# Three reordered places in a single-core cross-attention kernel: weight-block cuts, the first low parts of the y stage and of the scores, and the loads of the third scores

## The chip, the cores and the metric

The kernel runs on one core of one Trainium2 chip. The metric is the device time of one execution in microseconds (us). TensorE (PE) multiplies, VectorE (DVE) and ScalarE (ACT) do the elementwise work, GpSimd (POOL) does almost nothing here, and SyncE (SP) issues nearly all DMAs.

## What is computed

There are 16 batches; x is 256 x 1024 and the memory ctx is 256 x 512 in each.

```python
memory_proj = jnp.einsum('bme,de->bmd', memory, W_mem)
scores = jnp.einsum('bnd,bmd->bnm', hidden_states, memory_proj) / jnp.sqrt(jnp.float32(D))
attn = jax.nn.softmax(scores, axis=-1)
memory_context = jnp.einsum('bnm,bmd->bnd', attn, memory_proj)
gate_input = jnp.concatenate([hidden_states, memory_context], axis=-1)
gate = jax.nn.sigmoid(jnp.einsum('bnf,df->bnd', gate_input, W_gate) + b_gate)
fused = hidden_states + gate * memory_context
return _rmsnorm(fused, norm_w)
```

## The kernel before

Products are taken by a scheme with seven block products in place of eight (N_PROD, P7 = 7), and each operand is split into a high part (a copy of ScalarE into a rounded type) and a low part (raw minus high, a subtraction of VectorE). A product is then three matmuls: high x high, high x low and low x high. So every operand tile is first cut by ScalarE (`..._cut_high`), then by VectorE (`..._cut`), and only then read by TensorE.

Every engine has a program of its own, written out by hand; semaphores tie them together. An engine does its instructions strictly in the order in which they are written, so an instruction that waits holds back all that stand behind it on that engine. The stages are, in order:

1. The fold: a product of the two weights (k), stored to DRAM as k_spill.
2. The gx stage: 16 blocks x0 to x15 (one per batch), seven products each. In products 0 to 6 of block b, VectorE empties the banks with gx_out(b, i) (L840), makes the sums of the next x (x_sums) and cuts x four products ahead (x_cut, XH = 4). ScalarE makes the high parts (x_cut_high). In blocks 1 to 12 one weight block of the last stage is cut beside it: SP loads it (load_wp), VectorE takes no, one or two sums (wp_sums, L871), ScalarE cuts the high part (wp_cut_high, L530), VectorE the low part (wp_cut, L884), and SP stores both (store_wp). Two of the twelve blocks (T2 of each weight, in x5 and x11) need two sums.
3. The y stage: eight steps s (two batches each), seven products i. VectorE adds banks into y with y_add(s, i) for i = 1, 4, 5; ScalarE copies with y_copy; TensorE's product 3 of a step waits for the first y_add of the step, and product 6 for the second. In the last step scores(0) follow product 3, and turn_probs(0) follows product 5. yt and ct are the operands of the scores.
4. The passes b = 0 to 15 (mem_gate): in each, seven products of two halves (memory and gate), the scores of the pass after the next, turn_probs(b + 1) ahead of product 5, and context(b + 1) ahead of product 6. ScalarE empties banks with mem_copy(b, i), VectorE with mem_add and z_out. TensorE's product 5 of pass b waits for mem_copy(b, 3).

yt and ct have one buffer each. yt_raw and ct_raw may be loaded again when the scores that read them are done (s_mm). SP's program issues the loads and stores one by one, on one DMA queue, with waits in between: in particular the stores of the last y step (store_y(SB - 1)) are followed by the loads of zb and norm, then by a wait for the landing of all y stores (L421), because xrow is loaded where y stood.

Of the kernel before, what the change touches and what calls it, by code (L numbers as in the profile page):

```python
# [27 lines left out]
def build(nc, xt, x, ct, c, wn, wq_src, wt, g1, g2, b_gate, norm_w, out):  # L28
    B = x.shape[0]
# [4 lines left out]
    SB = B // 2  # L34
    SCALE = 1.0 / float(D) ** 0.5
    DMA = 16
    P7 = N_PROD

    with ExitStack() as ctx:
# [39 lines left out]
        XH = 4  # L79
# [172 lines left out]
        N_WP = len(wp_blocks)  # L252
# [29 lines left out]
        def _(sp):  # L282
# [114 lines left out]
                    for m in range(2):  # L397
                        sp.dma_start(wb0_raw[m][:, :, :], (wt, kd)[m][:, 0:2, HALF[0]]).then_inc(wb0_in[m], DMA)

            def load_scores(b):  # L400

                sp.wait_ge(s_mm, b)
                sp.dma_start(yt_raw[:, :, :], yd[b]).then_inc(yt_in, DMA)
                sp.dma_start(ct_raw[:, :, :], ct[b]).then_inc(ct_in, DMA)


            load_wb_high(1)
            load_scores(1)
            load_wb_high(2)
            sp.dma_start(zb[0][:, :, :], zd[0]).then_inc(zb_in[0], DMA)  # L410
            for i in range(3, P7):
                load_wb_high(i)
            sp.wait_ge(t_mm, 2)
            sp.dma_start(c_raw[:, :, :], c[1]).then_inc(c_in, DMA)
            load_scores(2)
            store_y(SB - 1)
            sp.dma_start(zb[1][:, :, :], zd[1]).then_inc(zb_in[1], DMA)
            sp.dma_start(norm[:, :], norm_w.rearrange("(a d) -> a d", a=1).to_broadcast((PART, D))
# [3 lines left out]
            for nb in range(NB):  # L422
                sp.dma_start(xrow[:, nb, :], x[0][:, nb, :]).then_inc(xrow_in[nb], DMA)
            for b in range(B):
                if 1 <= b < B - 2:
                    load_scores(b + 2)
                if b >= 1:
                    for nb in range(NB):
                        sp.wait_ge(row_done, 2 * b - 1 + nb)
                        sp.dma_start(out[b - 1][:, nb, :], xrow[:, nb, :]).then_inc(out_done[nb], DMA)  # L430
                    if b + 1 < B:
                        sp.dma_start(zb[(b + 1) % 2][:, :, :], zd[b + 1]).then_inc(zb_in[(b + 1) % 2], DMA)
                    for nb in range(NB if b + 1 < B else 0):
                        sp.wait_ge(out_done[nb], DMA * b)
                        sp.dma_start(xrow[:, nb, :], x[b][:, nb, :]).then_inc(xrow_in[nb], DMA)
                if b == B - 2:
                    sp.wait_ge(s_mm, B)
                    sp.dma_start(xlast[:, :, :], x[B - 1]).then_inc(xlast_in, DMA)
                if b + 2 < B:
                    sp.wait_ge(t_mm, 2 * (b + 2))  # L440
                    sp.dma_start(c_raw[:, :, :], c[b + 2]).then_inc(c_in, DMA)
# [48 lines left out]
        def _(act):  # L490
# [65 lines left out]
            g1_cut_high(T4)  # L556
            for n in range(XH, GX_LAST):
                x_cut_high(n)
                if P7 <= n - XH < P7 * (N_WP + 1) and (n - XH) % P7 == 5:
                    wp_cut_high((n - XH) // P7 - 1)  # L560


# [143 lines left out]
            for b in range(B):  # L706
                if b >= 1:
                    tanh(b - 1, 1)
                mem_copy(b, 0)
                if b >= 1:  # L710
                    square(b - 1, 0)
                    square(b - 1, 1)
                if b + 1 < B:
                    exps(b + 1)
                    if b >= 1:
                        c_cut_high(b + 1)
                else:
                    tanh_quarter(0)
                mem_copy(b, 2)
                if b == 0:  # L720
                    c_cut_high(1)
                elif b + 2 < B:
                    yt_cut_high(b + 2)
                mem_copy(b, 3)
                if b == 0:
                    yt_cut_high(2)
                if b + 2 < B:
                    ct_cut_high(b + 2)
                if b + 1 < B:
                    at_cut_high(b + 1)  # L730
                    tanh(b, 0)
                    t_cuts_high(b + 1)
                    mem_copy(b, 6)
                else:
                    square_quarter(0)
                    tanh_quarter(1)
                    square_quarter(1)
                    tanh_quarter(2)
                    tanh_quarter(3)
                    square_quarter(2)  # L740
                    square_quarter(3)
# [3 lines left out]
        def _(dve):  # L745
# [211 lines left out]
            for n in range(GX_LAST):  # L957
                b, i = n // P7, n % P7
                gx_out(b, i)
                if b == 0:  # L960
                    if i == 0:
                        g1_cut(B22)
                    elif i == 2:
                        g1_cut(T4)
                if b + 1 < B:
                    if i == (1 if b == 0 else 2):
                        x_sums(b + 1, 0)
                        x_sums(b + 1, 1)
                    elif i in (3, 4):
                        x_sums(b + 1, i - 1)  # L970
                if n + XH < GX_LAST:
                    x_cut(n + XH)
                if 1 <= b <= N_WP:

                    sums = WP_SUMS[wp_blocks[b - 1][1]]
                    if i == 5:
                        for j in range(sums):
                            wp_sums(b - 1, j)
                    elif i == 6:
                        wp_cut(b - 1)  # L980
                if b == B - 1:

                    if i == 1:
                        y_sums(0, 0)
                        y_sums(0, 1)
                    elif i == 2:
                        y_sums(0, 2)
                        ws_sums(S1)
                    elif i == 3:
                        ws_sums(S2)  # L990
                    elif i == 4:
                        ws_sums(S3)
                        y_cut(0)
                    elif i == 5:
                        ws_sums(S4)
                        y_cut(1)
            y_cut(2)
            ws_cut(0)
            ws_cut(1)
            y_cut(3)  # L1000

            def wb0_cut(m):
                dve.wait_ge(wb0_high, m + 1)
# [62 lines left out]
            for s in range(SB):  # L1066
                for i in range(P7):
                    n = P7 * s + i
                    if i in (1, 4, 5):
                        y_add(s, i)  # L1070
                    if s + 1 < SB:
                        if i == 3:
                            y_sums(s + 1, 0)
                            y_sums(s + 1, 1)
                        elif i == 4:
                            y_sums(s + 1, 2)
                    if i == (0 if s >= 1 else 1):
                        y_sums(s, 3)
                    if n == 1:
                        ws_cut(2)  # L1080
                    if n == P7 * (SB - 1) + 1:
                        yt_cut(0)
                        ct_cut(0)
                    if 1 <= n < Y_LAST - YH:
                        y_cut(n + YH)
                    if n == 1:
                        ws_cut(3)
                    if s == 2 and i in (2, 6):
                        wb0_cut(i == 6)
                    if s == SB - 1:  # L1090
                        if i == 3:
                            maxima(0)
                            probs(0)
                        elif i == 4:
                            c_cut(0)
                        elif i == 5:
                            at_cut(0)
                            yt_cut(1)
                            ct_cut(1)
# [66 lines left out]
            for b in range(B):  # L1166
                if 1 <= b < B - 1:
                    fuse(b - 1, 1)
                z_out(b, 0)
                if b == B - 1:  # L1170
                    fuse(b - 1, 1)
                mem_add(b, 1)
                z_out(b, 1)
                if b + 1 < B:
                    maxima(b + 1)
                if b >= 1:
                    scale_rows(b - 1, 0)
                if b + 1 < B:
                    probs(b + 1)
                z_out(b, 2)  # L1180
                if b >= 1:
                    scale_rows(b - 1, 1)
                z_out(b, 3)
                if b + 1 < B:
                    c_cut(b + 1)
                if 1 <= b < B - 2:
                    yt_cut(b + 2)
                if b == B - 1:
                    fuse_quarter(0)
                mem_add(b, 4)  # L1190
                z_out(b, 4)
                if b + 1 < B:
                    at_cut(b + 1)
                if b == 0:
                    yt_cut(2)
                if b + 2 < B:
                    ct_cut(b + 2)
                mem_add(b, 5)
                if b == B - 1:
                    fuse_quarter(1)  # L1200
                z_out(b, 5)
                if b + 1 < B:
                    t_first(b + 1)
                    z_out(b, 6)
                    fuse(b, 0)
                    t_second(b + 1)
# [245 lines left out]
```

## Time and profile before

| | |
|---|---|
| median of three runs | 933.41 us (932.96 to 933.55) |
| the profiled execution | 933.55 us, span 931.7 us |
| mean granted clock of TensorE | 0.997 |
| TensorE busy | 921.0 us (99%) |
| VectorE busy | 742.1 us (80%) |
| ScalarE busy | 419.6 us (45%) |
| DMA moved | 187.51 MB |

The span goes from the first to the last instruction of the profiled execution; its own time is 1.85 us longer. The gx stage begins at about 50 us, the y stage at 356, the passes at 526. A matmul's end is modelled and it overlaps the next one, so the distance from one start to the next is the one to read. An engine's idle time is named with what ended it.

### The profile page before, as it was taken

The numbers are of one execution on the slowest core, as the hardware profiler recorded it, in microseconds if no ns is written. First come the engines' busy times: TensorE is split into PE (matmuls) and PEld (weight loads), VectorE is DVE, ScalarE is ACT, GpSimd is POOL, SyncE is SP. The second block draws the span as 40 slices with busy tenths as digits, with TensorE's granted clock in tenths as the row PEclk, the third lists the DMA queues.
The fourth block names the chain that finished last, engine by engine and source line by source line (L and its number), as shares of the span: only waits on it lengthen the run. The fifth ranks groups of instructions, "written<-read, shape, count | busy, mean of one in ns | idle before, by whom it ended". The sixth has DMA issues, their size and how long they took to land.

```text
span 931.7 us, 13154 instructions
## 1 busy us (share of the span) xinstructions
PE 921.0 (99%) x5084; PEld 804.3 (86%) x5084; DVE 742.1 (80%) x1013; ACT 419.6 (45%) x652; POOL 53.9 (6%) x74
## 2 busy tenths in 40 slices
PE   9999999999999999999999999999999999999996
PEld 8878888888888889999999988888888888888884
DVE  5986677776777679877777689888889888988887
ACT  5442222322223225454445456555555656555553
POOL 0000000000000000000000011001111111111002
PEclk9999999999999999999999999999999999999998
DMA  9434567465665745456666945655555454545552
GB/s 353 174 128 159 204 217 257 164 231 190 214 241 195 255 159 173 146 196 233 217 231 232 389 181 199 203 204 204 200 184 196 168 173 182 168 175 183 203 181 91
DMA packets 45806, 187.51 MB, mean 201 GB/s; under 512 B 4656, under 2 KB 6704, under 8 KB 36656
## 3 DMA queue, kind: packets, MB, share of 16 engines
q1 hardware_dynamic: 45456, 186.14, 56.4%
q8 instruction: 41, 0.67, 0.3%
q10 hardware_dynamic: 288, 0.52, 0.2%
q14 instruction: 21, 0.17, 0.1%
HBM read 130.02 MB, written 56.62 MB: 200 GB/s over the span
## 4 chain that ended last, share of the span: by engine, by line
PE 92%; DVE 4%; DMA 1%; issue 1%; ACT 1%; SPq 1%; POOL 0%; DVEq 0%; POOLq 0%
PE psum L1222 30%; PE psum L1224 30%; PE psum L1223 30%; DMA g_raw<-in_g 1%; DVE g_l L747 1%; PE psum L1304 1%; DVE wn_l L747 0%; DVE z L858 0%; SPq L285 0%; DVE g_raw L775 0%; DVE g_raw L792 0%; DVE g_raw L781 0%; DVE g_raw L787 0%; DVE k_out L868 0%; SPq L290 0%
## 5 line engine op out<-in xcount | busy, mean ns | idle before, releaser
L1222 PE MATMUL psum<-g1h,xh 128*128 128x512 f32 x448 | 174.7, 390 | 0.5 <-ACT k_out L492 0.2
L1223 PE MATMUL psum<-g_l,xh 128*128 128x512 f32 x448 | 174.3, 389 | 0.0
L1222 PEld LDWEIGHTS psum<-g1h,xh 128*128 128x128 f32 x448 | 84.1, 188 | 19.6 <-issue 2.3
L1224 PE MATMUL psum<-g1h,xs_l 128*128 128x512 f32 x256 | 99.6, 389 | 0.0
L1223 PEld LDWEIGHTS psum<-g_l,xh 128*128 128x128 f32 x448 | 84.1, 188 | 17.5
L492 ACT ACTIVATE xh<-xs_raw 128x512 fp32r<-128x512 f32 x64 | 40.3, 632 | 119.0 <-PE psum L1224 119.0
L1123 DVE TENSOR_TENSOR zb<-psum,zb 128x512 f32<-128x512 f32 x112 | 76.8, 686 | 15.8 <-PE psum L1224 15.7
L1224 PE MATMUL psum<-g1h,xsum_l 128*128 128x512 f32 x192 | 74.8, 389 | 0.0
L858 DVE TENSOR_TENSOR z<-psum,bias 128x512 f32<-128x512 f32 x64 | 44.2, 690 | 36.3 <-PE psum L1224 36.3
L1222 PE MATMUL psum<-yh,ws_h 128*128 128x256 f32 x256 | 72.4, 283 | 0.0
L1224 PE MATMUL psum<-yh,ws_l 128*128 128x256 f32 x256 | 72.4, 283 | 0.0
L463 POOL TENSOR_TENSOR stat<-stat 128x1 f32<-128x1 f32 x30 | 19.7, 658 | 860.2 <-ACT zb L690 860.2
L492 ACT ACTIVATE xh<-xsum_raw 128x512 fp32r<-128x512 f32 x48 | 30.1, 628 | 79.8 <-PE psum L1224 74.3
L858 DVE TENSOR_TENSOR z<-psum,z 128x512 f32<-128x512 f32 x48 | 33.2, 691 | 37.7 <-PE psum L1224 37.7
L1224 PEld LDWEIGHTS psum<-g1h,xs_l 128*128 128x128 f32 x256 | 48.0, 188 | 9.9
L685 ACT ACTIVATE zb<-zb 128x1024 f32<-128x1024 f32 x30 | 31.7, 1055 | 50.8 <-DVE zb L1123 50.8
L1222 PE MATMUL psum<-yh,wn_h 128*128 128x256 f32 x192 | 54.4, 283 | 0.0
L1224 PE MATMUL psum<-yh,wn_l 128*128 128x256 f32 x192 | 54.3, 283 | 0.0
L690 ACT ACTIVATE zb<-xrow 128x1024 f32<-128x1024 f32 x30 | 31.8, 1061 | 44.7 <-DVE xrow L1134 44.7
L1222 PEld LDWEIGHTS psum<-yh,ws_h 128*128 128x128 f32 x256 | 49.2, 192 | 0.0
L1224 PEld LDWEIGHTS psum<-yh,ws_l 128*128 128x128 f32 x256 | 49.2, 192 | 0.0
L747 DVE TENSOR_TENSOR t_l<-t_full,th 128x256 fp32r<-128x256 f32 x48 | 20.2, 422 | 32.4 <-ACT th L492 32.4
(174 smaller groups left out, 2570.3 us busy)
## 6 DMA issues: line engine op xcount, KB each, us to landing
xs_raw<-in_xt SPq DMA_DIRECT2D x16, 1024.0 KB, 4.8
z_spill<-z SPq DMA_DIRECT2D x16, 1024.0 KB, 7.8
zb<-z_spill SPq DMA_DIRECT2D x16, 1024.0 KB, 7.1
xrow<-in_x SPq DMA_DIRECT2D x30, 512.0 KB, 6.5
out<-xrow SPq DMA_DIRECT2D x30, 512.0 KB, 3.9
xb_raw<-in_xt SPq DMA_DIRECT2D x8, 1024.0 KB, 8.6
xa_raw<-in_xt SPq DMA_DIRECT2D x8, 1024.0 KB, 5.0
y_spill<-y SPq DMA_DIRECT2D x16, 512.0 KB, 9.7
```

The costliest lines, as they stand in the source:

```text
L463: pool.tensor_tensor(guarded[:, nb:nb + 1], meansq[:, nb:nb + 1], eps, ALU.add).then_inc(guarded_done, 1)
L492: return nc.scalar.activation(dst, src, ACT.Copy)
L685: nc.scalar.activation(zb[b % 2][:, nb, :], zb[b % 2][:, nb, :], ACT.Tanh, scale=0.5).then_inc(tanh_done, 1)
L690: nc.scalar.activation(zb[b % 2][:, nb, :], xrow[:, nb, :], ACT.Square, scale=SCALE, accum_out=meansq[:, nb:nb + 1]).then_inc(sq_done, 1)
L747: return nc.vector.tensor_tensor(dst, src, high.bitcast(F32), ALU.subtract)
L858: nc.vector.tensor_tensor(dst, bank(bk), more, ALU.add).then_inc(gx_z, 1)
L1123: nc.vector.tensor_tensor(dst, bank(bk), dst, ALU.add).then_inc(z_done, 1)
L1222: nc.tensor.matmul(tile, ah, mh, start=start, stop=False, skip_group_check=True)
L1223: nc.tensor.matmul(tile, ah, ml, start=False, stop=False, skip_group_check=True)
L1224: return nc.tensor.matmul(tile, al, mh, start=False, stop=stop, skip_group_check=True)
L1304: last = nc.tensor.transpose(psum[:, 5, N * mb + PART * nb:N * mb + PART * nb + PART], prob[:, nb, PART * mb:PART * mb + PART], ident[:, :])
```

## The change

Three places are written in another order. No operation is added or taken away.

- In the gx stage the wp block is cut one product earlier: sums at products 3 and 4 (were both at 5), high part behind x's cut of product 4 (was 5), low part at product 5 (was 6).
- In the y stage, on VectorE: y_sums(0, 3) and the third ws cut now stand ahead of y_add(0, 1). In the last step yt_cut(0) and ct_cut(0) stand behind the y cuts of products 1 and 2; both stood ahead of the y cut of product 1.
- The loads of the scores of pass 2: SP issues them behind the y stores, zb, norm and xrow; they stood ahead of these. ScalarE's cut of yt for them stands ahead of mem_copy(0, 3), was behind it; VectorE's yt cut stands ahead of mem_add(0, 4), was behind at_cut(1). With that pass 0 has the order that passes 1 to 13 had already.

```diff
@@ SP
-            load_scores(1)
+            sp.wait_ge(s_mm, 1)
+            sp.wait_ge(y_stored[0], 2 * DMA)
+            sp.dma_start(yt_raw[:, :, :], yd[1]).then_inc(yt_in, DMA)
+            sp.dma_start(ct_raw[:, :, :], ct[1]).then_inc(ct_in, DMA)
...
-            load_scores(2)
             store_y(SB - 1)
...
             for b in range(B):
-                if 1 <= b < B - 2:
-                    load_scores(b + 2)
+                if b + 2 < B:
+                    sp.wait_ge(s_mm, b + 2)
+                    sp.dma_start(yt_raw[:, :, :], yd[b + 2]).then_inc(yt_in, DMA)
+                    sp.dma_start(ct_raw[:, :, :], ct[b + 2]).then_inc(ct_in, DMA)
@@ ACT
-                if P7 <= n - XH < P7 * (N_WP + 1) and (n - XH) % P7 == 5:
+                if P7 <= n - XH < P7 * (N_WP + 1) and (n - XH) % P7 == 4:
                     wp_cut_high((n - XH) // P7 - 1)
...
                     c_cut_high(1)
-                elif b + 2 < B:
+                if b + 2 < B:
                     yt_cut_high(b + 2)
                 mem_copy(b, 3)
-                if b == 0:
-                    yt_cut_high(2)
@@ DVE
-                    if i == 5:
-                        for j in range(sums):
-                            wp_sums(b - 1, j)
-                    elif i == 6:
+                    if i == 3 and sums == 2:
+                        wp_sums(b - 1, 0)
+                    elif i == 4 and sums >= 1:
+                        wp_sums(b - 1, sums - 1)
+                    elif i == 5:
                         wp_cut(b - 1)
...
             y_cut(3)
+            y_sums(0, 3)
...
-                    if i == (0 if s >= 1 else 1):
+                    if s >= 1 and i == 0:
                         y_sums(s, 3)
-                    if n == 1:
-                        ws_cut(2)
-                    if n == P7 * (SB - 1) + 1:
-                        yt_cut(0)
-                        ct_cut(0)
                     if 1 <= n < Y_LAST - YH:
                         y_cut(n + YH)
-                    if n == 1:
-                        ws_cut(3)
+                    if s == 0 and i < 2:
+                        ws_cut(2 + i)
...
+                        if i == 1:
+                            yt_cut(0)
+                        elif i == 2:
+                            ct_cut(0)
...
-                if 1 <= b < B - 2:
+                if b + 2 < B:
                     yt_cut(b + 2)
...
-                if b == 0:
-                    yt_cut(2)
```

In the programs of the engines this reads as follows at the three places. First VectorE at the start of the y stage; y_160 is the y of step 0 (the row is y_add(0, 1)), xb_raw<-xb_raw is y_sums(0, 3). Before:

```order
L747 TENSOR_TENSOR ws_l<-ws_raw,ws_h 128x1024 [waits ws_high]
L747 TENSOR_TENSOR yt_0_l<-yt_0_raw,yh_157 128x1024 [waits y_high]
L955 TENSOR_TENSOR y_160<-psum,y_160 128x512 [waits y_copied,y_mm]
L906 TENSOR_TENSOR xb_raw<-xb_raw 128x1024
L747 TENSOR_TENSOR ws_l<-ws_raw,ws_h 128x1024 [waits ws_high]
```

After:

```order
L743 TENSOR_TENSOR ws_l<-ws_raw,ws_h 128x1024 [waits ws_high]
L743 TENSOR_TENSOR yt_0_l<-yt_0_raw,yh_157 128x1024 [waits y_high]
L902 TENSOR_TENSOR xb_raw<-xb_raw 128x1024
L743 TENSOR_TENSOR ws_l<-ws_raw,ws_h 128x1024 [waits ws_high]
L951 TENSOR_TENSOR y_160<-psum,y_160 128x512 [waits y_copied,y_mm]
```

The y_add has moved behind two full-size steps. Second, VectorE in the last step of the y stage; the row of y_161 is y_add(7, 1), yt_l and ct_l are the low parts for scores(0), the xb_l rows are y_cut(53) and y_cut(54). Before:

```order
L955 TENSOR_TENSOR y_161<-psum,y_161 128x512 [waits y_copied,y_mm]
L747 TENSOR_TENSOR yt_l<-yt_raw,yt_h 128x1024 [waits yt_high]
L747 TENSOR_TENSOR ct_l<-ct_raw,ct_h 128x1024 [waits ct_high]
L747 TENSOR_TENSOR xb_l<-xb_raw,yh_159 128x1024 [waits y_high]
L747 TENSOR_TENSOR xb_l<-xb_raw,yh_157 128x1024 [waits y_sum,y_high]
```

After:

```order
L951 TENSOR_TENSOR y_161<-psum,y_161 128x512 [waits y_copied,y_mm]
L743 TENSOR_TENSOR xb_l<-xb_raw,yh_159 128x1024 [waits y_high]
L743 TENSOR_TENSOR yt_l<-yt_raw,yt_h 128x1024 [waits yt_high]
L743 TENSOR_TENSOR xb_l<-xb_raw,yh_157 128x1024 [waits y_sum,y_high]
L743 TENSOR_TENSOR ct_l<-ct_raw,ct_h 128x1024 [waits ct_high]
```

The low part of ct has moved behind y_cut(54). Third, SP between the last weight load and the loop over the passes; y_161 is stored by store_y(7), zb_213 is zb of pass 1. Before:

```order
L414 DMA c_raw<-in_c 128x1024 [waits t_mm]
L403 DMA yt_raw<-y_spill 128x1024 [waits s_mm]
L404 DMA ct_raw<-in_ct 128x1024
L382 DMA y_spill<-y_161 128x1024 [waits y_added,y_copied]
L382 DMA y_spill<-y_161 128x1024
L417 DMA zb_213<-z_spill 128x2048
L418 DMA norm<-in_norm_w 128x1024
L423 DMA xrow<-in_x 128x1024 [waits y1_stored,y0_stored]
```

After:

```order
L411 DMA c_raw<-in_c 128x1024 [waits t_mm]
L382 DMA y_spill<-y_161 128x1024 [waits y_added,y_copied]
L382 DMA y_spill<-y_161 128x1024
L413 DMA zb_213<-z_spill 128x2048
L414 DMA norm<-in_norm_w 128x1024
L419 DMA xrow<-in_x 128x1024 [waits y1_stored,y0_stored]
L419 DMA xrow<-in_x 128x1024
L423 DMA yt_raw<-y_spill 128x1024 [waits s_mm]
L424 DMA ct_raw<-in_ct 128x1024
```

The loads of yt and ct have moved behind six DMAs and behind SP's wait for the y stores. At the same place ScalarE's rows (mem is mem_copy(0, 2) and then mem_copy(0, 3)) are, before:

```order
L492 ACTIVATE mem<-psum 128x512 [waits mem_mm]
L492 ACTIVATE c_h<-c_raw 128x1024 [waits c_in]
L492 ACTIVATE mem<-psum 128x512 [waits mem_mm]
L492 ACTIVATE yt_h<-yt_raw 128x1024 [waits yt_in]
L492 ACTIVATE ct_h<-ct_raw 128x1024 [waits ct_in]
```

After:

```order
L490 ACTIVATE mem<-psum 128x512 [waits mem_mm]
L490 ACTIVATE c_h<-c_raw 128x1024 [waits c_in]
L490 ACTIVATE yt_h<-yt_raw 128x1024 [waits yt_in]
L490 ACTIVATE mem<-psum 128x512 [waits mem_mm]
L490 ACTIVATE ct_h<-ct_raw 128x1024 [waits ct_in]
```

The cut of yt, with its wait for the load, now stands ahead of mem_copy(0, 3).

## Rows read from the trace of the kernel before

**Rows 1.** The page's part 1, busy time, share of the span and instructions.

```profile
PE 921.0 (99%) x5084; PEld 804.3 (86%) x5084; DVE 742.1 (80%) x1013; ACT 419.6 (45%) x652; POOL 53.9 (6%) x74
```

**Rows 2.** Timeline of VectorE, block x5 to x6: start, length, what, [idle before].

```profile
165.11 1.23 DVE L878 TENSOR_TENSOR wp_other<-wp_raw,wp_third 128x1024 f32<-128x1024 f32 x1
...
168.04 0.69 DVE L747 TENSOR_TENSOR xsum_l<-xsum_raw,xh 128x512 fp32r<-128x512 f32 x1 [1.10 <-ACT xh L492]
...
169.78 0.68 DVE L858 TENSOR_TENSOR z<-psum,bias 128x512 f32<-128x512 f32 x1
```

**Rows 3.** Timeline of TensorE, x6, from product 1 to product 2.

```profile
170.19 0.39 PE L1224 MATMUL psum<-g1h,xs_l 128*128 128x512 f32 x1
170.61 0.47 PE L1222 MATMUL psum<-g1h,xh 128*128 128x512 f32 x1
```

**Rows 4.** Timeline of VectorE, start of the y stage.

```profile
361.28 1.22 DVE L747 TENSOR_TENSOR yt_l<-yt_raw,yh 128x1024 fp32r<-128x1024 f32 x1
362.42 0.69 DVE L955 TENSOR_TENSOR y<-psum,y 128x512 f32<-128x512 f32 x1
363.02 1.22 DVE L906 TENSOR_TENSOR xb_raw<-xb_raw 128x1024 f32<-128x1024 f32 x1
364.15 1.22 DVE L747 TENSOR_TENSOR ws_l<-ws_raw,ws_h 128x1024 fp32r<-128x1024 f32 x1
```

**Rows 5.** Timelines of TensorE: y product 3, scores(0), product 5 of pass 0.

```profile
364.83 0.28 PE L1222 MATMUL psum<-yh,ws_h 128*128 128x256 f32 x1
...
508.83 0.28 PE L1222 MATMUL psum<-ct_h,yt_h 128*128 128x256 f32 x1
...
540.53 0.48 PE L1222 MATMUL psum<-wb_5h,th 128*128 128x512 f32 x1
```

**Rows 6.** Timeline of VectorE, last step of the y stage.

```profile
505.01 1.22 DVE L747 TENSOR_TENSOR ct_l<-ct_raw,ct_h 128x1024 fp32r<-128x1024 f32 x1
...
507.73 1.23 DVE L747 TENSOR_TENSOR xb_l<-xb_raw,yh 128x1024 fp32r<-128x1024 f32 x1 [0.36 <-ACT yh L492]
```

**Rows 7.** Timeline of SP's DMA issues, 523 to 541 us.

```profile
523.86 0.33 SPq L414 DMA_DIRECT2D c_raw<-in_c  x1
526.74 0.32 SPq L403 DMA_DIRECT2D yt_raw<-y_spill  x1
...
527.71 0.85 SPq L382 DMA_DIRECT2D y_spill<-y  x2
...
540.14 0.82 SPq L423 DMA_DIRECT2D xrow<-in_x  x2
```

**Rows 8.** DMA view by issue, KB, us to landing; xrow's min/median/max; last, yt at 511.9.

```profile
c_raw<-in_c SPq DMA_DIRECT2D x1, 512.0 KB, 10.9
...
yt_raw<-y_spill SPq DMA_DIRECT2D x1, 512.0 KB, 9.6
ct_raw<-in_ct SPq DMA_DIRECT2D x1, 512.0 KB, 10.6
...
DMA to landing us min/median/max: 4.9/5.4/5.8
...
yt_raw<-y_spill SPq DMA_DIRECT2D x1, 512.0 KB, 3.9
```

**Rows 9.** Timeline of ScalarE, pass 0.

```profile
536.29 0.60 ACT L492 ACTIVATE mem<-psum 128x512 f32<-128x512 f32 x1
536.78 1.05 ACT L492 ACTIVATE yt_h<-yt_raw 128x1024 fp32r<-128x1024 f32 x1
537.75 1.06 ACT L492 ACTIVATE ct_h<-ct_raw 128x1024 fp32r<-128x1024 f32 x1
```

**Rows 10.** By stretch: us, PE busy (matmuls), granted clock, DMA share, GB/s.

```profile
1.40:4.80 3.40, 3.34 (x16) 1.00 0.83 268
...
922.90:926.40 3.50, 0.00 (x0) 1.00 0.00 0
926.60:931.70 5.10, 0.00 (x0) 0.50 0.53 206
```

More of the change, by code:

```diff
@@ L398, in _ @@
                         sp.dma_start(wb0_raw[m][:, :, :], (wt, kd)[m][:, 0:2, HALF[0]]).then_inc(wb0_in[m], DMA)
[L400 to L404, printed above, removed]
             load_wb_high(1)
-            load_scores(1)
+            sp.wait_ge(s_mm, 1)
+            sp.wait_ge(y_stored[0], 2 * DMA)
+            sp.dma_start(yt_raw[:, :, :], yd[1]).then_inc(yt_in, DMA)
+            sp.dma_start(ct_raw[:, :, :], ct[1]).then_inc(ct_in, DMA)
             load_wb_high(2)
@@ L1090, in _ @@
                     if s == SB - 1:
-                        if i == 3:
+                        if i == 1:
+                            yt_cut(0)
+                        elif i == 2:
+                            ct_cut(0)
+                        elif i == 3:
                             maxima(0)
```

## Prediction

> **What bounds the kernel now.** I read the page first, then the timeline of TensorE, then that of the engines that feed it. TensorE is busy for 921.0 of 931.7 us [rows 1]; what is left is the start before its first transpose and the tail behind its last matmul. In between its matmuls start at even steps, 0.23 us apart for 512 columns and 0.12 for 256, and the busy engines beside it only matter where one of them makes it late. So a change of order can win no more than the few short gaps that stand in that stream, and it can lose any amount: whatever delays TensorE once is never caught up. I therefore went through each moved instruction and asked for the TensorE product that waits for it, and by how much it was early.
>
> **Part 1, the wp block cut one product earlier (L559, L976 to L980).** Two of the twelve weight blocks need two sums. In block x5 both stand in a row at VectorE's product 5, the second at 165.11; ScalarE's cut of x waits behind the wp cut, so VectorE's next low part starts only at 168.04 after 1.10 us idle, and the evacuation that frees the bank runs at 169.78 [rows 2]. TensorE, whose last start is 170.19, should go on at 170.42 and goes on at 170.61, and the first matmul then takes 0.47 instead of 0.39 us [rows 3]: 0.20 + 0.08 = 0.28 us. The pattern stands twice (x5 and x11). After the change one sum stands at product 3, one at 4, the cut at 5. Counted from the end of product 3 with 0.6 us for a half-size and 1.14 for a full-size step (the start-to-start distances in [rows 4]), the work of products 3 and 4 is 2.9 us each against a product's 2.72, ScalarE ends the wp cut at 7.2 and the following x cut at 7.7, VectorE is done with the wp cut at 9.5, and the evacuation of the next block's product 0 runs at 10.9, when its data comes. TensorE wants it at 13.6. The two waits go: **-0.56 us**. Its stores and loads start earlier by some 3 us and nobody has waited for them. The other ten blocks have one sum or none and stay early.
>
> **Part 2, the start of the y stage.** Here VectorE is behind. After the cut at 361.28 it does y_add(0, 1) at 362.42, then the sum y_sums(0, 3) at 363.02 and the first ws cut at 364.15 [rows 4]. TensorE's product 3 waits for that y_add (its bank is the one that y_add empties) and starts at 364.83 [rows 5]; it is 1.7 us early now. The change puts y_sums and the ws cut, 2 x 1.14 us, ahead of it: it starts at 362.42 + 2.27 = 364.69, ends 0.69 later at 365.38, and TensorE goes on 0.15 behind an end on VectorE (170.46 to 170.61 in [rows 2, 3]), with the 0.08 of a restart. 365.53 - 364.83 + 0.08 = **+0.78 us**. The work up to y_cut(5) is the same, so nothing else comes later.
>
> **Part 3, the cuts of the first scores.** Before, yt_cut(0) and ct_cut(0) run ahead of y_cut(53), the latter at 505.01, and scores(0) follows on TensorE at 508.83 [rows 5, 6], with 2.6 us to spare. After, ct_cut(0) stands behind y_cut(54), and that one waits for ScalarE: it starts at 507.73, just behind the copy that TensorE's own progress releases [rows 6]. It can't move. So ct_cut(0) runs from 507.73 + 1.14 = 508.87 to 510.09, and scores(0) goes on at 510.24 instead of 508.83: 1.41 + 0.08 = **+1.48 us**. The softmax and turn_probs(0) behind it shift as a whole, as do the loads that SP sends when the scores are done.
>
> **Part 4, the loads of scores 2.** This is the large one. SP issues c_raw at 523.86, yt and ct of pass 2 at 526.74, the two y stores behind them, then zb and norm, and then waits until the stores have landed: the xrow loads go out at 540.14 [rows 7]. The queue is full all this time: c lands 10.9 us after its issue (534.8), yt 9.6 (536.3), ct 10.6 after 527.1 (537.7), and the second xrow 5.8 after 540.5 (546.3) [rows 7, 8]. Everything lands in the order of issue. From the stores' landing (540.1) to that of the last xrow (546.3) zb (twice the size), norm and xrow take 6.2 us, 1.24 per 512 KB.
> The change takes yt and ct out from between c and the stores and sends them behind xrow. The 2.9 us that they took (534.8 to 537.7) are won by all behind: stores landed at 537.2, xrow issued then, xrow landed at 543.4, yt issued at 538.1 and landed 1.6 later (as 534.8 to 536.3) at **544.9**, ct at 546.3.
> At the same time ScalarE's cut of yt moves from behind mem_copy(0, 3) to ahead of it. Before, the copy runs at 536.29 and the cut at 536.78 [rows 9]. After, ScalarE is free at 536.3, stands still until 544.9, cuts (the next starts 0.97 later, as 536.78 to 537.75 [rows 9]), and the copy runs from 545.9 to 546.5. TensorE's product 5 of pass 0 needs exactly this copy; it starts at 540.53 now [rows 5] and would start at 546.7: **+6.2 us**. Behind the waiting cut on ScalarE stand the copy, ct's cut, at_h and tanh; on VectorE yt's low part, mem_add(0, 4), z_out(0, 4) and at_cut(1). These need 2.8 us after 546.5 (at_h ends at 548.0, at_cut at 549.3), product 5 keeps TensorE until 549.5, so context(1) finds them ready, by 0.2 us, and no second wait follows. From pass 1 on the order is the old one.
>
> **The clock.** After TensorE's last matmul the granted clock stays full until 926.4 and stands at 0.50, 1.2 GHz, from 926.6 on, some 3.6 us after its end [rows 10]. A stop of 6.2 us in pass 0 is longer. At the kernel's start, sixteen transposes take the first 3.4 us [rows 10], 0.21 us each; their speed doubles after that. If TensorE comes back at half rate and stays there as long, half of 3.4 us is lost: **+1.7 us**. The bounds are 0 (it stays up, or rises at once) and 3.4 (twice as long). I take 1.7.
> The Trainium skill says the same in its page "TensorE: Matmul & The Clock Gate", section "HAM oscillation — how this bites in real kernels": a wait for data that is long enough sends the clock to half, and the matmuls behind it start cold. Without it the sum would be 1.7 us lower.
>
> **Sum** against the profiled execution's own 933.55 (span 931.7 and 1.85 around it; the median of the runs is 933.41): -0.56 + 0.78 + 1.48 + 6.2 + 1.7 = +9.6, so **943.1**.
>
> **Rivals.**
> - *The clock doesn't fall.* 933.55 + 7.9 = 941.4. For it: the one fall that the trace shows came at the end, and where within a stop it comes can vary. Against: 6.2 is well over 3.6.
> - *The loads overtake.* On an idle queue yt landed 3.9 us after its issue [rows 8]. If the moved one did so, it would be there at 542.0, TensorE would lose 3.3 instead of 6.2, and the clock might hold: 938.5. Against: here each load lands behind all that was issued before it. The skill's page "DMA: Bandwidth & Descriptors", section "Queues, rings and completion order", says that a later transfer may complete before an earlier one; the trace doesn't show it for transfers of this size.
> - *No wait in pass 0: not slower.* If the y stores, issued at 524.2 now, were served ahead of the weight loads that fill the queue, they would land by 528 to 530, yt would follow some 5 us on, and ScalarE would find it. It decides at 538.8: with yt landed by then the copy still ends before TensorE needs it. The time is 933.55 - 0.56 + 0.78 + 1.48 = 935.2, within 0.2%. Against: the queue has served in order up to there.
> - *A second wait.* context(1) has 0.2 us to spare by my sum. If zb or xrow come slower, or at_cut(1) ends after product 5, another 0.5 to 3 us are lost: 944 to 946.
> - *The parts do only what the gaps say* (parts 2 to 4 all hidden): 933.0, no change. That needs three separate mistakes.
>
> **How the numbers follow.** As forecast, clock falling: 0.63. No fall: 0.15. Overtaking: 0.05. Second wait or a longer cold stretch: 0.08. No wait in pass 0, or parts 2 and 3 hidden besides: 0.06. The rest, 0.03, is spread. The range reaches from just under the case without the fall to the forecast with most of a longer cold stretch: 940.6 to 945.2. About 0.2% (1.9 us) is what a measurement of this kernel can tell from no change: faster 0.01, same 0.06, slower 0.93.
>
> **What would show it.** In the profile after: TensorE's starts at x6 and x12 product 2 without a gap; waits of TensorE for VectorE of about 0.7 us at the y stage's product 3 and 1.4 us before scores(0); one for ScalarE of about 6 us in pass 0, with SP's yt issue behind xrow, some 12 us after the first product of the pass starts; a slice with a granted clock under full behind it. Wrong it is if ScalarE's yt cut finds its data without idling, if yt lands ahead of xrow, if the clock stays at full, or if a wait stands in a later pass.

## The result and the profile after

The changed kernel takes 948.26 us (median of four runs, 946.97 to 948.86) against 933.35 before; the ratio is 1.0158, 95% interval 1.0141 to 1.0176. The profiled execution took 949.02 us with a span of 947.2. The forecast was 943.1 with a range of 940.6 to 945.2: the direction was right, the loss was 14.9 us and not 9.6, and one term had the wrong sign.

The page's busy line, the answer to [rows 1]:

```profile
PE 924.4 (98%) x5084; PEld 807.1 (85%) x5084; DVE 741.7 (78%) x1013; ACT 420.0 (44%) x652; POOL 53.9 (6%) x74
```

The work is the same, TensorE is busy 3.4 us longer for the same 5084 matmuls, and the span is 15.5 us longer, so about 12 us are waits. The view of TensorE's waits of the kernel after (us in total, times, longest) names them. It counts from the modelled end of the last matmul; counted from start to start, as in the account below, a wait comes out 0.15 to 0.25 us longer.

```profile
PE psum L1217 <- ACT mem L490: 7.3, 1, 7.3
PE psum L1217 <- DVE z L854: 3.4, 2, 1.9
PE psum L1228 <- POOL ident L455: 1.5, 1, 1.5
PE psum L1217 <- DVE ct_l L743: 1.2, 1, 1.2
PE psum L1217 <- DVE y L951: 0.6, 1, 0.6
```

Three of the four new waits were forecast. The second line was not: it is part 1, which was to win 0.56 us.

**Part 1.** Timeline of VectorE in block x5 of the kernel after, the place of [rows 2]:

```profile
157.99 0.68 DVE L743 TENSOR_TENSOR xs_l<-xs_raw,xh 128x512 fp32r<-128x512 f32 x1
162.15 1.22 DVE L877 TENSOR_TENSOR wp_raw<-wp_raw,wp_other 128x1024 f32<-128x1024 f32 x1 [3.48 <-DMA wp_third<-in_wt]
163.29 0.68 DVE L854 TENSOR_TENSOR z<-psum,z 128x512 f32<-128x512 f32 x1
```

The first sum now waits 3.48 us for a load, and behind it stands the evacuation that TensorE's product 6 needs. On TensorE:

```profile
161.79 0.39 PE L1219 MATMUL psum<-g1h,xsum_l 128*128 128x512 f32 x1
164.12 0.47 PE L1217 MATMUL psum<-g1h,xh 128*128 128x512 f32 x1 [1.95 <-DVE z L854]
```

Why the load is late stands in SP's issues:

```profile
145.89 0.34 SPq L345 DMA_DIRECT2D xs_raw<-in_xt  x1
147.07 0.33 SPq L338 DMA_DIRECT2D wb_high_spill<-wp_h  x1
...
154.58 0.38 SPq L333 DMA_DIRECT2D wp_raw<-in_wt  x1
...
155.52 0.47 SPq L333 DMA_DIRECT2D wp_third<-in_wt  x1
```

The stores go out earlier as forecast (147.07, against 149.52 before), but they stand behind the load of x in the queue, and the next loads must wait for their landing. The second store lands 7.1 us after its issue, against 3.6 in the kernel before. The load of x, the row ahead of the stores, is slower too. Its landing, after and then before:

```profile
xs_raw<-in_xt SPq DMA_DIRECT2D x1, 1024.0 KB, 6.2
xs_raw<-in_xt SPq DMA_DIRECT2D x1, 1024.0 KB, 4.8
```

So the loads of the tiles leave at 154.58, where they left at 153.51. The third tile lands at 162.1; the first sum waits for all three tiles, and VectorE was free for it at 158.7.

**Parts 2 and 3** came as forecast. VectorE and TensorE at the start of the y stage, the answer to [rows 4] and the first of [rows 5]:

```profile
366.63 1.22 DVE L743 TENSOR_TENSOR ws_l<-ws_raw,ws_h 128x1024 fp32r<-128x1024 f32 x1
367.77 0.69 DVE L951 TENSOR_TENSOR y<-psum,y 128x512 f32<-128x512 f32 x1
...
368.60 0.35 PE L1217 MATMUL psum<-yh,ws_h 128*128 128x256 f32 x1 [0.56 <-DVE y L951]
```

and ahead of scores(0), the answer to [rows 6]:

```profile
511.56 1.23 DVE L743 TENSOR_TENSOR xb_l<-xb_raw,yh 128x1024 fp32r<-128x1024 f32 x1 [0.45 <-ACT yh L490]
512.70 1.22 DVE L743 TENSOR_TENSOR ct_l<-ct_raw,ct_h 128x1024 fp32r<-128x1024 f32 x1
...
514.07 0.36 PE L1217 MATMUL psum<-ct_h,yt_h 128*128 128x256 f32 x1 [1.25 <-DVE ct_l L743]
```

**Part 4.** SP's issues in the kernel after, the answer to [rows 7]; by now everything is 5.3 us later than before:

```profile
529.16 0.33 SPq L411 DMA_DIRECT2D c_raw<-in_c  x1
529.59 0.85 SPq L382 DMA_DIRECT2D y_spill<-y  x2
...
543.77 0.81 SPq L419 DMA_DIRECT2D xrow<-in_x  x2
544.62 0.43 SPq L423 DMA_DIRECT2D yt_raw<-y_spill  x1
```

ScalarE, the answer to [rows 9], and TensorE's product 5 of pass 0:

```profile
541.19 1.06 ACT L490 ACTIVATE c_h<-c_raw 128x1024 fp32r<-128x1024 f32 x1 [0.64 <-DMA c_raw<-in_c]
551.70 1.06 ACT L490 ACTIVATE yt_h<-yt_raw 128x1024 fp32r<-128x1024 f32 x1 [9.44 <-DMA yt_raw<-y_spill]
552.66 0.58 ACT L490 ACTIVATE mem<-psum 128x512 f32<-128x512 f32 x1
...
553.38 0.76 PE L1217 MATMUL psum<-wb_5h,th 128*128 128x512 f32 x1 [7.30 <-ACT mem L490]
553.94 0.63 PE L1218 MATMUL psum<-wb_5l,th 128*128 128x512 f32 x1
```

The matmuls behind the wait take 0.63 us instead of 0.39, and start 0.43 us apart instead of 0.23. By stretch (us, PE busy, granted clock, DMA share, GB/s), as in [rows 10]:

```profile
545.50:548.70 3.20, 0.58 (x5) 1.00 0.92 326
548.90:553.30 4.40, 0.00 (x0) 0.50 0.48 192
553.40:559.00 5.60, 5.60 (x14) 0.50 0.00 0
559.10:561.80 2.70, 2.70 (x24) 1.00 0.03 6
```

The clock fell to 1.2 GHz during the wait and came back 5.6 us into the work behind it.

**The account.** I set each product's start in the kernel after against its start before; the difference grows only at a few places:

| place | loss, us | forecast |
|---|---|---|
| up to x0 product 5 | -0.2 | 0 |
| x5 and x11 product 6 (less the old waits of 0.3 each) | +3.3 | -0.56 |
| y product 3 | +0.8 | +0.78 |
| scores(0) | +1.5 | +1.48 |
| pass 0, wait | +7.5 | +6.2 |
| pass 0, half clock | +2.6 | +1.7 |
| sum | +15.5 | +9.6 |

### The profile page after: what moved, and what is told of

Read it like the earlier page. It is cut to its first block, busy times and chain, and to the rows that moved or that the text cites. A ratio compares the mean times of both kernels' runs of the same rounds, so it can differ in the third digit from the quotient of the medians.

```text
span 947.2 us, 13155 instructions
## 1 busy us (share of the span) xinstructions
PE 924.4 (98%) x5084; PEld 807.1 (85%) x5084; DVE 741.7 (78%) x1013; ACT 420.0 (44%) x652; POOL 53.9 (6%) x74
## 4 chain that ended last, share of the span: by engine, by line
PE 88%; DMA 5%; DVE 4%; issue 1%; ACT 1%; SPq 0%; POOL 0%; DVEq 0%; POOLq 0%; ACTq 0%
PE psum L1217 29%; PE psum L1218 29%; PE psum L1219 29%; DMA wb_low_spill<-wp_l 1%; DMA y_spill<-y 1%; DMA yt_raw<-y_spill 1%; DMA wp_third<-in_wt 1%; PE psum L1299 1%; DMA wp_third<-k_spill 1%; PE psum L1228 1%; PE psum L1243 1%; DVE z L854 0%; DVE ws_l L743 0%; DVE wp_raw L877 0%; DVE yt_l L743 0%
```

## The experiments

All but the last are edits of the kernel before; "as in the change" means the lines of the diff above. Medians, with the ratio to the kernel before and its interval.

### Each part alone

Part 1 alone (the ACT and DVE lines on wp).

```diff
-                if P7 <= n - XH < P7 * (N_WP + 1) and (n - XH) % P7 == 5:
+                if P7 <= n - XH < P7 * (N_WP + 1) and (n - XH) % P7 == 4:
...
-                    if i == 5:
-                        for j in range(sums):
-                            wp_sums(b - 1, j)
-                    elif i == 6:
+                    if i == 3 and sums == 2:
+                        wp_sums(b - 1, 0)
+                    elif i == 4 and sums >= 1:
+                        wp_sums(b - 1, sums - 1)
+                    elif i == 5:
                         wp_cut(b - 1)
```

> Only part 1 of the change: the weight blocks are cut one product earlier, the rest as before. My theory after the result: in x5 and x11 the first sum now waits for the third tile's load, since the load can't start before the store of the block ahead has landed. Expected: first sum about 6 us behind the end of product 3, a wait of TensorE for VectorE of 1.9 and 1.5 us ahead of product 6 of x5 and x11, the two waits of before (0.28 each) gone, and 933.4 + 3.3 = 936.7 us. Rival, the term of the prediction: -0.56 us, 932.8, with the sums finding their data.

Measured: 940.72 us (939.32 to 941.57), ratio 1.0079 (1.0064 to 1.0094). The mechanism holds, but the expected 936.7 was missed by 4.0 us: part 1 costs 7.3 us alone, more than twice the 3.3 that it costs in the whole change. The stretches of TensorE show why (us, PE busy, granted clock, DMA share, GB/s):

```profile
160.00:164.60 4.60, 2.57 (x12) 1.00 0.78 309
164.80:168.10 3.30, 3.30 (x9) 0.50 0.03 7
168.30:172.00 3.70, 3.70 (x18) 1.00 0.49 126
```

```profile
162.18 0.39 PE L1225 MATMUL psum<-g1h,xsum_l 128*128 128x512 f32 x1
164.60 0.64 PE L1223 MATMUL psum<-g1h,xh 128*128 128x512 f32 x1 [2.04 <-DVE z L858]
...
283.42 0.47 PE L1223 MATMUL psum<-g1h,xh 128*128 128x512 f32 x1 [2.71 <-DVE z L858]
```

Counted from start to start TensorE waits 2.2 us in x5 and 2.9 us in x11. Behind each of the two waits the clock goes to half for 3.4 us, which costs 1.7. In the profile of the whole change, with waits of 2.1 and 1.6 us, it did not. Waits 5.1, clock 3.4, less 0.6 for the old waits: 7.9 us in this profile, which took 941.49. The clock doesn't fall twice in every execution: the two of 941.5 and 941.6 us had a mean granted clock of 0.994 and 0.993, the two of 939.3 and 940.0 us one of 0.996, nearer to the 0.997 of the kernel before.

Parts 2 and 3 alone (the DVE lines of the y stage).

```diff
             y_cut(3)
+            y_sums(0, 3)
...
-                    if i == (0 if s >= 1 else 1):
+                    if s >= 1 and i == 0:
                         y_sums(s, 3)
-                    if n == 1:
-                        ws_cut(2)
-                    if n == P7 * (SB - 1) + 1:
-                        yt_cut(0)
-                        ct_cut(0)
...
-                    if n == 1:
-                        ws_cut(3)
+                    if s == 0 and i < 2:
+                        ws_cut(2 + i)
...
+                        if i == 1:
+                            yt_cut(0)
+                        elif i == 2:
+                            ct_cut(0)
```

> Only parts 2 and 3: y_sums and the ws cut ahead of y_add(0, 1), and yt_cut(0), ct_cut(0) behind the y cuts in the last y step. Expected by the prediction's terms 0.78 + 1.48: 933.4 + 2.3 = 935.7 us, with two waits of TensorE for VectorE of 0.6 to 0.7 us at the y stage's product 3 and 1.2 to 1.4 ahead of scores(0), and no other. Rival: the delay of the y stage shifts it against its loads and a further wait appears or one of the two is given back.

Measured: 935.70 us (935.42 to 935.99), ratio 1.0025 (1.0014 to 1.0035): +2.3 us, as the terms said, and two waits in its trace (1.2 for ct_l, 0.5 for y). Nothing else moved.

Part 4 alone (SP's loads and the cuts of yt).

```diff
             sp.dma_start(c_raw[:, :, :], c[1]).then_inc(c_in, DMA)
-            load_scores(2)
             store_y(SB - 1)
...
-                if 1 <= b < B - 2:
+                if b + 2 < B:
                     load_scores(b + 2)
@@ ACT
-                elif b + 2 < B:
+                if b + 2 < B:
                     yt_cut_high(b + 2)
                 mem_copy(b, 3)
-                if b == 0:
-                    yt_cut_high(2)
@@ DVE
-                if 1 <= b < B - 2:
+                if b + 2 < B:
                     yt_cut(b + 2)
...
-                if b == 0:
-                    yt_cut(2)
```

> Only part 4: the loads of the scores of pass 2 behind the y stores, zb, norm and xrow, and ScalarE's and VectorE's cut of yt ahead of mem_copy(0, 3) and mem_add(0, 4). Expected: TensorE waits 7.5 us for mem_copy(0, 3) as in the whole change, the clock stands at half for 5 to 6 us of the matmuls behind it (2.6 us), 933.4 + 10.1 = 943.5 us. Rival: the wait is the 6.2 us of the prediction and the extra 1.3 came from the shift by the other parts; then 942.2.

Measured: 943.17 us (942.81 to 943.29), ratio 1.0106 (1.0089 to 1.0122): +9.8 us. The rival falls: the wait in pass 0 is long without the other parts too.

```profile
546.53 1.06 ACT L491 ACTIVATE yt_h<-yt_raw 128x1024 fp32r<-128x1024 f32 x1 [9.95 <-DMA yt_raw<-y_spill]
```

yt is there at 546.5, where the prediction had 544.9. c was 0.7 us late already (11.9 us after its issue at 523.6), the second xrow 2.0 (6.8 instead of 5.8 us after its issue at 538.5). That c is late is no accident of this execution. In all seven profiles in which the y stores are issued directly behind c it lands 11.5 to 12.0 us after its issue; in the seven in which the loads of yt and ct stand between, 10.4 to 11.3. The prediction had left c at 10.9.

The same kernel in one more execution, profiled too:

> Placeholder run of part 4 alone, one look at the spread of its wait: the wait of TensorE for mem_copy(0, 3) between 7.3 and 7.9 us, half clock for 3.4 to 6.8 us around it, 942.5 to 943.5 us.

Measured: 943.48 us. TensorE's wait is 7.3 us (7.7 in the first), and the clock is at half for 10.2 us, 5.1 of them behind the wait. The expectation had at most 6.8; the first profile has 6.8, 4.1 of them behind the wait. So the wait and the cost of the clock each move by about half a microsecond between executions of one kernel.

### Which half of part 4

SP's half alone: the loads late, all cuts as before (the first two hunks of the diff above).

> Only SP's half of part 4: the loads of yt and ct of pass 2 come late, the cuts stay where they were, behind mem_copy(0, 3). If the cut's place is what hurts: product 5 of pass 0 starts on time and the time is near 933.4 to 935. If the late load is what hurts wherever the cut stands: ScalarE's at_h still stands behind both cuts, so context(1) waits until ct has landed, its cut (1.0), at_h (0.6) and at_l (0.7) are done: 7 to 8 us, with the clock's fall, and 943 to 945 us. I expect the second.

Measured: 942.19 us (941.81 to 942.60), ratio 1.0096 (1.0081 to 1.0111). The copy runs on time now, at 536.35, and ScalarE's at_h is late instead:

```profile
545.68 1.06 ACT L491 ACTIVATE yt_h<-yt_raw 128x1024 fp32r<-128x1024 f32 x1 [8.74 <-DMA yt_raw<-y_spill]
546.92 1.06 ACT L491 ACTIVATE ct_h<-ct_raw 128x1024 fp32r<-128x1024 f32 x1 [0.19 <-DMA ct_raw<-in_ct]
547.89 0.58 ACT L491 ACTIVATE at_h<-psum 128x512 fp32r<-128x512 f32 x1
```

The wait has moved from product 5 to context(1), 5.9 us long, and the half clock behind it costs 2.4. The expected 7 to 8 us of wait were too much, and the time lies 0.8 us under the expected 943 to 945, but it is far from the 933.4 to 935 of the other case.

The cuts' half alone: the cuts ahead of mem_copy(0, 3) and mem_add(0, 4), SP as before.

> The other half of part 4: the cuts of yt stand ahead of mem_copy(0, 3) and mem_add(0, 4), as in the change, but SP's loads stay where they were. yt lands at 536.3, when ScalarE is free, so the copy is 1.0 us later and ends at 537.9, 2.6 us ahead of TensorE's product 5. Expected 933.4 us, no wait in pass 0. If the cut's place cost anything by itself, a wait for mem_copy(0, 3) would show.

Measured: 933.47 us (933.22 to 933.69), ratio 1.0000 (0.9990 to 1.0009). ScalarE:

```profile
536.92 1.06 ACT L492 ACTIVATE yt_h<-yt_raw 128x1024 fp32r<-128x1024 f32 x1 [0.95 <-DMA yt_raw<-y_spill]
537.88 0.58 ACT L492 ACTIVATE mem<-psum 128x512 f32<-128x512 f32 x1
```

The place of the cut costs nothing while the data is there in time, and the late load alone costs 8.8 of part 4's 9.8 us. Whether the last 1.0 is the cut's place is open: yt also landed 0.9 us sooner in the profile of the late loads alone (545.7 against 546.5).

SP's loads ahead of its wait for the y stores, with the cuts as in the change:

```diff
-            load_scores(2)
             store_y(SB - 1)
...
                          ).then_inc(norm_in, DMA)
+            load_scores(2)
             for p in range(2):
```

> Part 4, but SP issues the loads of yt and ct ahead of its wait for the y stores, right behind norm, so that they no longer stand behind that wait and xrow. By the order of the queue yt then lands two 512 KB transfers (2.5 us) sooner: TensorE waits about 5 us instead of 7.7, and the clock still falls: 940 to 941 us. Rival: the loads are late for another reason than their place (the y stores' own writes, for example); then the wait stays at 7 us or more and the time at 943.

Measured: 940.63 us (938.17 to 941.05), ratio 1.0070 (1.0053 to 1.0086).

```profile
543.22 1.06 ACT L492 ACTIVATE yt_h<-yt_raw 128x1024 fp32r<-128x1024 f32 x1 [7.05 <-DMA yt_raw<-y_spill]
```

Issued at 526.3, 12.7 us sooner than in part 4 alone, yt lands only 3.3 sooner, 16.9 us after its issue: what counts is the bytes ahead of it in the queue. By its place, two transfers of 512 KB further forward, 2.5 us were expected. TensorE's wait is 4.6 us.

### The clock

Part 4 alone, with the wait on TensorE filled. The extra matmuls write a bank that context(1) overwrites, and nothing reads their results:

```diff
                 if b + 1 < B:
                     turn_probs(b + 1)
+                if b == 0:
+                    pe.wait_ge(t_copied, 2)
+                    for _ in range(32):
+                        nc.tensor.matmul(bank(7), th[:, 0, 0, :], wb_h[0][4][:, 0, :], start=True, stop=True,
+                                         skip_group_check=True)
                 mem_gate(b, 5)
```

> Part 4 alone with 32 extra matmuls of 512 columns (7.3 us) on TensorE between turn_probs(1) and product 5 of pass 0, into a bank that context(1) overwrites; their results are not used. They fill the wait for mem_copy(0, 3), so the granted clock should stay at full. If the clock's fall costs what the traces show (half rate for the first 11 to 14 matmuls of the product, 2.0 to 2.6 us), the time is 943.3 - 2.3 = 941.0 us although 32 matmuls more are done. If the slow matmuls had another cause (the copy's bank, the weights' landing), they stay slow and the time stays at 943.

Measured: 941.14 us (940.91 to 941.62), ratio 1.0083 (1.0068 to 1.0098), 2.0 us less than part 4 alone with 32 matmuls more. TensorE:

```profile
540.37 7.55 PE L1402 MATMUL psum<-wb_4h,th 128*128 128x512 f32 x32
548.05 0.47 PE L1217 MATMUL psum<-wb_5h,th 128*128 128x512 f32 x1
548.36 0.40 PE L1218 MATMUL psum<-wb_5l,th 128*128 128x512 f32 x1
```

Product 5 starts where it did in part 4 alone (548.22) and its matmuls take 0.40 instead of 0.63 us. So the slow matmuls are the clock's, and 2.0 of the 9.8 us.

### Part 1's load

Part 1 with a semaphore of its own for the third tile:

```diff
-        wp_loads_by = list(accumulate(len(WP_FROM[i]) for _, i in wp_blocks))
+        wp_loads_by = list(accumulate(min(2, len(WP_FROM[i])) for _, i in wp_blocks))
...
-                    sp.dma_start(place[:, :, :], src[:, 2 * e:2 * e + 2, HALF[d]]).then_inc(wp_in, DMA)
+                    sp.dma_start(place[:, :, :], src[:, 2 * e:2 * e + 2, HALF[d]]
+                                 ).then_inc(wp3_in if place is wp_third else wp_in, DMA)
...
                 if j == 1:
 
+                    dve.wait_ge(wp3_in, DMA * (1 + n // 6))
                     dve.wait_ge(wp_sum, wp_sums_by[n] - 1)
```

> Part 1 alone, with one difference: the third tile of the two long blocks lands on a semaphore of its own, so that the first sum waits only for the two tiles that it reads, and the second sum for the third. If the third tile's load is the cause of part 1's loss, the first sum starts 1.3 to 2.3 us earlier, TensorE's waits ahead of product 6 of x5 and x11 fall under 0.5 us, the clock holds, and the time is 932.8 to 933.8 us. If it is something else in the new order of VectorE (two sums and x_sums in two products), the time stays at 936 to 941.

Measured: 932.92 us (932.69 to 934.25), ratio 0.9997 (0.9988 to 1.0007), against 940.72 without this. VectorE in x5:

```profile
159.14 1.22 DVE L884 TENSOR_TENSOR wp_raw<-wp_raw,wp_other 128x1024 f32<-128x1024 f32 x1
...
162.14 1.23 DVE L881 TENSOR_TENSOR wp_other<-wp_raw,wp_third 128x1024 f32<-128x1024 f32 x1
```

No wait in x5, one of 0.4 us in x11. Without the wait for the third tile nothing of part 1's loss is left, and the sum that waited for it doesn't read it.

Part 1 with the stores ahead of the two long blocks held back:

```diff
                 sp.wait_ge(wp_low, n + 1)
+                if n in (3, 9):
+                    sp.wait_ge(gx_mm, P7 * (n + 2) + 1)
```

> Part 1 alone, with SP's stores of the blocks ahead of the two long ones held back by one more product of TensorE (2.7 us), about where they stood before the change. If the earlier store bought nothing, because it lands right behind the load of x wherever it is issued, the third tile lands no later than in part 1 alone (161.2 to 162.6) and the waits are no longer than there: 935 to 940 us. If the round trip of the store were what counts, holding it by 2.7 us makes the waits 2.7 us longer each: 945 us and more.

Measured: 935.08 us (934.43 to 935.71), ratio 1.0019 (1.0009 to 1.0028). Later stores gave a better time than part 1 alone, by 5.6 us. The stores were held back by 1.0 us in x5 and 1.6 in x11, not by the whole product (2.7 us) that the expectation names: counted from SP's load of x in the same block, they went out at 2.8 us instead of 1.7 and 1.2. The loads of the tiles all the same went out sooner, at 7.3 and 7.4 us instead of 7.8 and 8.9, and in x5 the sum ran at 15.5 instead of 16.4:

```profile
161.07 1.22 DVE L883 TENSOR_TENSOR wp_raw<-wp_raw,wp_other 128x1024 f32<-128x1024 f32 x1 [2.73 <-DMA wp_third<-in_wt]
```

So the earlier store didn't only buy nothing, it lost time. All fourteen profiles, each with two long blocks, agree (us, counted from the issue of the load of x):

| stores issued | blocks | load of x landed | loads of the tiles issued |
|---|---|---|---|
| 3.4 | 18 | 4.6 to 4.9 | 7.4 to 7.5 |
| 2.2 to 2.8 | 3 | 4.8 to 4.9 | 7.3 to 7.4 |
| 1.2 to 1.8 | 7 | 5.2 to 6.4 | 7.6 to 8.9 |

A store issued less than 2 us behind the load of x made that load land later, and with it all that followed. Why a store so close behind slows the load no run here shows. The waits of TensorE were 1.4 and 1.0 us here, and the clock stayed at full, which is worth more (3.4 us) than their shortening (2.7).

### The sums one product apart, one product later

The kernel before with the first of two sums at product 4:

```diff
-                    if i == 5:
-                        for j in range(sums):
-                            wp_sums(b - 1, j)
+                    if i == 4 and sums == 2:
+                        wp_sums(b - 1, 0)
+                    elif i == 5 and sums >= 1:
+                        wp_sums(b - 1, sums - 1)
```

> The kernel before with one difference: in the two long blocks the first sum stands at product 4 and the second at 5 (both at 5 before), the cuts stay at 5 and 6. The third tile lands about when the first sum wants it (161.2), and the second sum ends about 1 us sooner than before, so the two waits of 0.28 us go: 932.9 us, a gain of 0.06% that only the trace can show. If the first sum waits long for the tile, a wait ahead of product 2 or 6 shows and nothing is won.

Measured: 932.71 us (932.44 to 933.37), ratio 0.9992 (0.9983 to 1.0001). The two waits of 0.28 us are gone from its trace (x6 and x12 product 2) and none has come:

```profile
161.93 1.22 DVE L881 TENSOR_TENSOR wp_raw<-wp_raw,wp_other 128x1024 f32<-128x1024 f32 x1 [0.35 <-DMA wp_third<-in_wt]
```

The median is the lowest of all, by less than the interval can tell from no change.

### The whole change with the third tile mended

The changed kernel with the edit of the third tile's semaphore above.

> The whole change with the semaphore of its own for the third tile. The parts should add up: 933.4 - 0.5 (e5) + 2.3 (e2) + 9.8 (e3) = 945.0 us against the change's 948.3. If the wait in pass 0 depends on the shift by the other parts, the sum doesn't close by more than 1 us.

Measured: 945.80 us (944.82 to 947.28), ratio 1.0135 (1.0118 to 1.0152), 0.8 us over the sum of the parts (945.0), with the forecast waits in it, that of pass 0 at 7.6, while those of x5 and x11 have come down from 3.4 to 0.6:

```profile
PE psum L1221 <- ACT mem L493: 7.6, 1, 7.6
...
PE psum L1221 <- DVE z L857: 0.6, 2, 0.5
```

## Why the prediction was right and where it was wrong

**Part 1, -0.56 us: wrong in sign, and the largest miss (3.9 us in the profiled execution, more where the clock falls).** The step that failed is "its stores and loads start earlier by some 3 us and nobody has waited for them". Neither half was read from a row. The loads wait for the landing of the stores, and those stand behind the load of x, so the loads left at 154.6, later than the 153.5 before. Stores put 1.2 us behind the load of x instead of 3.4 even slowed it, from 4.8 us to 6.2. And nobody had waited because the sums stood at product 5. In the kernel before, the third tile was issued at 154.45 and landed at 161.2:

```profile
wp_third<-in_wt SPq DMA_DIRECT2D x1, 512.0 KB, 6.7
```

VectorE was done with product 3's work at 158.8 there, so a sum put at product 3 had to wait 2.4 us even with the loads where they were. With the landing about there (161.1, the run with later stores) part 1 cost 1.7 us; the rest of its 7.3 alone is the later landing and the clock. The two old waits did go, as the step said.

**Parts 2 and 3, +0.78 and +1.48: right**, 0.8 and 1.5 in the profile, 2.3 together when alone.

**Part 4, +6.2: right in mechanism, 1.3 us too small** (7.5 to 8 us in the profiles). The mis-sized term is yt's landing. The prediction kept c's landing and let all behind it win the full 2.9 us, so yt was to land 21.0 us after c's issue. With its order of issue it landed 21.8 to 23.0 after it, in six profiles. 0.6 to 1.1 us of the delay stand at c already, which lands later when the stores are directly behind it; the rest came in between c and the second xrow. The halves show that the late load alone causes nearly all of the loss and that its own place in the queue decides; the cut's place chooses whether product 5 or context(1) waits.

**The clock, +1.7: it fell, and cost 2.6** in the profiled execution, 2.0 by the run that kept it up. The bounds of 0 to 3.4 held. The mis-sized term is the 3.4 us of slow work taken from the kernel's start: behind the wait it was 5.6 us here, and 4.1 and 5.1 in the two profiles of part 4 alone. The mechanism that the Trainium skill's page "TensorE: Matmul & The Clock Gate" describes, section "HAM oscillation — how this bites in real kernels", is the one that the traces show: full clock before the wait, 0.50 in it and for 5.6 us behind.

**The rivals.** None of them came. The loads didn't overtake: yt landed behind xrow, in the order of issue. Pass 0 did wait. The clock did fall; one of the four runs with the loads ahead of SP's wait took 938.17 us at a mean granted clock of 0.995, where the others took 940.5 to 941.1 at 0.993, which fits a shorter fall, but that run has no trace. The second wait didn't come: context(1) followed product 5 at once. And none of the rivals was a wait in part 1, so the range of 940.6 to 945.2 had no room for it. Part 1 isn't all of the miss, though: the whole change without most of that wait measured 945.8, still over the range, mostly because pass 0 waited 7.9 us from start to start and not 6.2.

## What to carry to other kernels

When a step is moved ahead, list the landing time of every transfer that it waits for, and the chain that issues them; that a step never waited where it stood says nothing about where it will stand. In a kernel whose TensorE never stops, the price of a wait is its length plus the clock that it may lose. A queue that is full for 20 us must be read as an order of bytes: issuing 13 us sooner moved a landing by 3. And don't take a load's landing from the old order when a store moves up behind it: here that made the load of x 0.4 to 1.6 us slower and c about 1.

## What the runs showed that I had not expected

In its profile part 1 alone lost the clock behind both of its waits, of 2.2 and 2.9 us, for 3.4 us each (1.7 us lost each time), while waits of 2.1 and 1.6 us in the whole change cost no clock. A store issued close behind a load made the load itself land later, in the gx stage and at c alike. And the landing of yt, counted from c's issue, differed by up to 1.1 us between executions with the same order of DMAs there.
